# Layer 2 of a decoder block: ScalarE instead of GpSimd scales the exponentials by the inverse row sums

**Trace summary.** How to read it: one execution, slowest core, us unless ns; L and a number is a source line. 1 busy time by engine, 2 the same in 40 slices (tenths; PEclk the granted TensorE clock), 3 DMA queues, 4 the chain that set the end, 5 groups by cost and what they waited for, 6 DMA issues and landing times.

```text
span 1388.5 us, 26058 instructions
## 1 busy us (share of the span) xinstructions
PE 1364.5 (98%) x7855; PEld 1199.9 (86%) x7855; DVE 1046.0 (75%) x1892; ACT 842.7 (61%) x2886; POOL 599.2 (43%) x945
## 2 busy tenths in 40 slices
PE   8999999999999998999999999999999999999998
PEld 7888888888888887988888888888888888888887
DVE  5777777777777777777677687786877877778888
ACT  5545454545454555567677666676766767666543
POOL 1313131313131327564455454544545545456765
PEclk9999999999999999999999999999999999999999
DMA  7343434343434354466776667767766667667001
GB/s 250 91 115 90 117 91 114 91 113 91 113 91 113 91 144 115 121 177 187 211 206 186 169 197 208 203 191 193 199 193 186 199 184 204 190 196 228 33 16 47
DMA packets 162952, 206.57 MB, mean 149 GB/s; under 512 B 18352, under 2 KB 115376, under 8 KB 162480
## 3 DMA queue, kind: packets, MB, share of 16 engines
q1 hardware_dynamic: 162864, 205.63, 52.7%
HBM read 129.53 MB, written 76.02 MB: 148 GB/s over the span
## 4 chain that ended last, share of the span: by engine, by line
PE 86%; DVE 6%; POOL 3%; issue 2%; ACT 2%; DMA 1%; SPq 0%; POOLq 0%; DVEq 0%; ACTq 0%
PE ps L620 23%; PE ps L545 18%; PE ps L523 12%; PE ps L506 11%; PE ps L605 9%; PE ps L579 6%; PE ps L572 3%; PE ps L672 1%; PE ps L574 1%; POOL pr L1477 1%; ACT pr L876 1%; DVE PL L1091 1%; ACT pr L952 1%; PE ps L702 1%; DVE junk L1155 1%
## 5 line engine op out<-in xcount | busy, mean ns | idle before, releaser
L1475 POOL TENSOR_TENSOR pr<-pr,rsum 128x128 f32<-128x128 f32 (+1 forms) x128 | 66.4, 519 | 670.8 <-DVE rsum L1200 670.8
L620 PE MATMUL ps<-woH,OH 128*128 128x512 f32 x512 | 201.9, 394 | 3.6 <-DVE OL L1091 2.7
L876 ACT ACTIVATE pr<-ps,nbias,qsc 128x256 f32<-128x256 f32 x256 | 141.2, 562 | 104.3 <-DVE nbias L1326 102.8
L620 PE MATMUL ps<-woL,OH 128*128 128x512 f32 x512 | 200.7, 392 | 0.0
L620 PE MATMUL ps<-woH,OL 128*128 128x512 f32 x512 | 200.2, 391 | 0.0
L797 ACT ACTIVATE OH<-ps 128x512 fp32r<-128x512 f32 x128 | 76.8, 600 | 162.3 <-PE ps L605 162.3
L1477 POOL TENSOR_SCALAR pr<-pr,rsum 128x128 f32<-128x128 f32 (+1 forms) x384 | 171.1, 461 | 0.0
L1229 DVE STREAM_TRANSPOSE pT<-pr 128x512 f32<-128x512 f32 (+1 forms) x125 | 121.4, 971 | 45.8 <-POOL pr L1477 45.8
L545 PE MATMUL ps<-wkH,xH 128*128 128x256 f32 x512 | 150.7, 294 | 3.1 <-DVE VL L1091 3.1
L545 PE MATMUL ps<-wkH,xL 128*128 128x256 f32 x512 | 145.4, 284 | 0.0
L545 PE MATMUL ps<-wkL,xH 128*128 128x256 f32 x512 | 145.3, 284 | 0.0
(11 more groups left out here) (169 smaller groups left out, 4196.3 us busy)
## 6 DMA issues: line engine op xcount, KB each, us to landing
turned_p<-pT SPq DMA_DIRECT2D x244, 128.0 KB, 2.5
PT<-turned_p SPq DMA_DIRECT2D x61, 512.0 KB, 3.6
turned_qk<-qkT SPq DMA_DIRECT2D x256, 96.0 KB, 2.1
QKt<-turned_qk SPq DMA_DIRECT2D x64, 384.0 KB, 3.7
rawq<-in_wq SPq DMA_DIRECT2D x64, 256.0 KB, 3.3
rawko<-in_wo SPq DMA_DIRECT2D x64, 256.0 KB, 4.1
turned_p<-pT SPq DMA_DIRECT2D x256, 64.0 KB, 1.8
PT<-turned_p SPq DMA_DIRECT2D x64, 256.0 KB, 2.7
```

Of the source, the lines that this page charges most:

```text
L620: mm = pe.matmul(ps[:, B_Y, :], l, r, start=n == 0 and i == 0, stop=n == HPG - 1 and i == 2)
L876: x = act.activation(pr[:, h, :].rearrange("p (j k r) -> p k j r", j=2, k=4), keys, ACT.Exp, bias=nbias[:, h:h + 1], scale=qsc[:, b % 2, h ...
```

**Starting point.**

| what | before |
|---|---|
| median of 3 runs | 1390.73 us (1390.69 to 1392.02) |
| profiled execution: its time, its span | 1390.27 us, 1388.5 us |
| TensorE matmul busy | 1364.5 us (98%) |
| VectorE busy | 1046.0 us (75%) |
| ScalarE busy | 842.7 us (61%) |
| GpSimd busy | 599.2 us (43%) |
| share of the chain that ended last | PE 86%, DVE 6%, POOL 3%, issue 2%, ACT 2% |

**Task.**

```python
kv = jnp.concatenate([context, latents], axis=1)
q = rms_norm(q, q_norm_w)
k = rms_norm(k, k_norm_w)
scores = jnp.einsum('bhgqd,bhkd->bhgqk', qg, k) * scale
probs = jax.nn.softmax(scores.astype(jnp.float32), axis=-1).astype(q.dtype)
out = jnp.einsum('bhgqk,bhkd->bhgqd', probs, v)
return out @ Wo
```

**Patch.** In `second`, GpSimd no longer calls `normalise(1, s)`. ScalarE gets a `normalise(s)` of four in-place copies, each with the head's column of `rsum` as its scale, which stands in its queue right behind `high_outputs(1, s - 2, b - 2)`. The semaphore `pool_p` becomes `p_ready`; for layer 2 ScalarE raises it. Layer 1 and the steps of `tail` keep the products on GpSimd.

```diff
-        pool_p = pair("pool_p")
+        p_ready = pair("p_ready")
...
-                pe.wait_ge(pool_p[1], s + 1)
+                pe.wait_ge(p_ready[1], s + 1)
...
+            def normalise(s):
+
+                act.wait_ge(dve_rs[1], s + 1)
+                for h in range(HPG):
+                    x = act.activation(pr[:, h, :], pr[:, h, :], ACT.Copy, scale=rsum[:, h:h + 1])
+                x.then_inc(p_ready[1], 1)
...
                 if live(g, b, -2):
                     high_outputs(1, s - 2, b - 2)
+                if live(g, b, 0):
+                    normalise(s)
                 if live(g, b, 1) and b in (2, 5):
                     high_queries_keys(g, b)
...
-                need(dve, pool_p[a], s)
+                need(dve, p_ready[a], s)
...
-                dve.wait_ge(pool_p[a], s + 1)
+                dve.wait_ge(p_ready[a], s + 1)
...
-                x.then_inc(pool_p[a], 1)
+                x.then_inc(p_ready[a], 1)
...
                 if b == 2 and live(g, b, 0):
                     split_wo(w)
-                if live(g, b, 0):
-                    normalise(1, s)
                 if live(g, b, 3):
```

**Estimate beforehand.** TensorE was taken to bound layer 2; the ScalarE-VectorE loop grows 1.48 - 0.19 = 1.29 us, less 0.52 slack is 0.77 a step, 47 us over 61 steps, cut to some 45: 1436 us, between 1410 and 1458.

**Outcome.** Change in run time: +3.0%.

The kernel with the change took 1431.61 us (median of 4 runs, 1430.46 to 1433.35) against 1390.71 us for the kernel before (4 runs, 1389.91 to 1392.02): 1.0298 times as long, 95% interval 1.0285 to 1.0311. The profiled execution has a span of 1431.5 us.

The account below looks back on a forecast made before the run.

Parts of the forecast that it names:

- TensorE bounds layer 2, so nothing can be gained, only lost: Between 700 and 1230 us TensorE is busy for all 530 us; the change gives nothing, costs if other engines fall behind.
- The price of a copy: Each scaled 128x256 copy in ScalarE's queue ahead of the values and keys: 0.37 us, 1.48 us for four.
- What the turning no longer waits: VectorE's turning of the probability blocks no longer waits for GpSimd's four products: 0.19 us a step saved.
- The slack of 0.52 us a step: VectorE's waits for TensorE at the maximum (22.9 us) and the residual (5.5 us) over 55 steps: the loop's slack.
- the loss forecast: ScalarE and VectorE's loop exceeds TensorE's step by 0.77 us, 47 us over the 61 steps that ScalarE normalises.
- the growth of the loop: The loop of ScalarE and VectorE beside TensorE grows by 1.48 - 0.19 = 1.29 us a step.
- TensorE will wait for the low probabilities, some 45 us: In layer 2 the loop's excess shows as TensorE waiting for the low probabilities, some 45 us in all.
- The way to the other side: Not slower: the scale costs nothing, four copies take 1.12 us, slack absorbs all, 1391 us; chance of within 0.2% 0.08.

**Why the prediction was right, and where its terms were off.**

The main cause: four scaled copies, 1.59 us a step, stand in ScalarE's queue between the high outputs and the values and keys; VectorE's in-order queue waits for the keys' squares before it goes on to the turning, the low probabilities and the next maximum (in steps 2 and 5 of each group it already waits for the high queries, which stand behind the copies there), and the loop of the two engines, 9.92 us before in a step without splits, takes 11.09 us. It can no longer make up for the steps with weight splits, and TensorE waits. The same copies added to the kernel before, with GpSimd still scaling, made it 1429.16 us beside 1390.14 us; added ahead of the exponentials instead, they left it at 1391.16 us.

- "TensorE bounds layer 2, so nothing can be gained, only lost": right as far as the change's gain goes. With the scaling left out on both engines TensorE stayed busy for 530 of 530 us and the kernel took 1385.96 us, 0.3% less than before; that is the most that relieving GpSimd could have brought.
- The price of a copy was estimated at 0.37 us from a 0.28 us pitch and 0.12 us more for a scale from a tile, which add up to 0.40 us; why 0.37 us was taken is not said. It measured 0.40 us, 1.59 us for four instead of 1.48. By the Trainium skill ("ScalarE: Activation LUTs", What ACT_TABLE_LOAD costs), an activation takes 186 ns and 0.833 ns an element, and 93 ns more for each operand that is a column of a tile, while successors overlap by about 93 ns: an estimate of 399 ns for a scaled copy of 256. The trace agrees, with 0.40 us.
- What the turning no longer waits was put at 0.19 us, the idle time named with GpSimd (10.1 us over the row's 55 turnings is 0.18 us). In the two steps without splits that were compared, the turning starts 0.34 us instead of 0.59 us behind the low values, and ScalarE goes on 0.48 us instead of 0.64 us after it began the high outputs. So the loop grew by 1.17 us in a step without splits, not by 1.29.
- The slack of 0.52 us a step was an average, and it was used as one: the loss forecast was 1.29 - 0.52 = 0.77 us a step, 47 us, shaved to 45. Measured are 5.07/8 = 0.63 us in a group read from the trace, and 40.9/61 = 0.67 us by the times. What was not foreseen is where it arises: after the change, steps without splits run at 11.09 to 11.10 us, no slower than TensorE's 11.17, and almost all of the loss lies in steps 2 to 5 of each group, where 45.01 us became 50.19. With two copies on ScalarE instead of four the cost was 7.1 us and not half of 40.9.
- That the sum came so close is in part luck. It put the growth of the loop 0.12 us a step too high (1.29 instead of 1.17 us) and had no term for the product that scales the maximum, which in step 2 of nearly every group took 0.99 us longer beside a split on GpSimd, 0.12 us a step in the mean. The two errors are of one size and go opposite ways.
- "TensorE will wait for the low probabilities, some 45 us": this step missed in size. That wait grew by 22.6 us; another 9.2 us is the wait for the low output weights, which VectorE splits in the same queue in step 2 of each group and which came late as well.
- The way to the other side (the slack takes all of it up, 1391 us) did not come about with four copies. It nearly did with two: 1397.20 us.

**What to carry to other kernels.**

Work put on an engine with 30% idle time (ScalarE before the change: 366.1 of 530 us busy) is free only if it stands where that engine idles: look up what waits behind it in its queue, and whether the loop through that waiter has slack; the same four copies cost 39 us behind the outputs and nothing ahead of the exponentials. Where some steps overrun the bounding engine and others make up for it, sum the loop over the whole pattern of steps and compare that sum with the bounding engine's, since the cost of an addition stays small until the sum is used up and then grows by all of it. A group of a trace that waits on the bounding engine (here the maximum and the residual, 28.4 us over 55 steps) is a measure of that slack.

**What was not expected of the hardware.**

In step 2 of each group the scaling of the maximum, a 128x4 product on VectorE, took 1.15 us instead of 0.16. VectorE and GpSimd in order of time, of the kernel after:

```profile
897.75 2.55 POOL L1467 TENSOR_TENSOR woL<-rawko,woH 128x512 fp32r<-128x512 f32 x2 [1.35 <-ACT woH L797]
897.92 1.22 DVE L1330 TENSOR_REDUCE nmax<-ps 128x4 f32<-128x1024 f32 x1
899.17 1.15 DVE L1335 TENSOR_TENSOR nbias<-nmax,qsc 128x4 f32<-128x4 f32 x1
```

The product ends at 900.32, when GpSimd's second split ends (897.75 + 2.55 = 900.30), while the maximum, which reads PSUM, ran beside the first split at its usual length. By the Trainium skill ("SBUF — State Buffer", SBUF: two separate sides) VectorE's operations with two inputs in SBUF and GpSimd's that read SBUF take a shared pair of ports in turn, each for a whole instruction. The trace agrees: the product began while the second split ran and ended 0.02 us behind it. It happened here because VectorE's loop runs late against GpSimd's splits: with the extra copies behind the outputs and GpSimd still scaling, the product took up to 1.15 us too; with nobody scaling, and with two heads on each engine, never more than 0.35 us. Once per group, in seven of the eight groups, it adds 0.99 us to the 13.75 us of step 2, 6.9 of the 40.9 us in all; it is an effect of the lateness and a part of its price, and was not removed by itself.
